# One program for preparation, attention and feed-forward, with identity products in the preparation

### Which function is being tuned?

```python
def layer0(x, cond, P, W, b):
    U, _ = jnp.linalg.qr(P)                       # 288 x 64
    R = expm(skew(silu(cond) @ W.T + b))          # 64 x 64 for each of 32 batches
    z = einsum('btn,nd->btd', x, U)
    return x + einsum('btd,nd->btn', einsum('btd,bde->bte', z, R) - z, U)

def layer1(x, c, ...):
    mod = silu(c) @ ada_w.T + ada_b               # six parts, the two gates through tanh
    h = modulate(rmsnorm(x, g1), scale_msa, shift_msa)
    q, k, v = heads(h @ qkv_w.T + qkv_b)
    q, k = rmsnorm(q, qg) * 18 ** -0.5, rmsnorm(k, kg)
    o = softmax(q @ k.T) @ v
    x = x + gate_msa * (o @ proj_w.T + proj_b)
    h2 = modulate(rmsnorm(x, g2), scale_mlp, shift_mlp)
    return x + gate_mlp * (gelu(h2 @ fc1_w.T + fc1_b) @ fc2_w.T + fc2_b)
```

### What does the change do?

All three stages become one block. The basis products 0 to 3 stay at the end of the preparation, and 4 to 15 are issued in attention's first three slots; their copies too. Attention's constants are set up in the preparation. The first pair's front (`head`) is issued inside attention's last two slots. The last batch's projection (`last`) is issued inside the first feed-forward slot. PSUM banks are shared between the stages, and UT, BD, part of the hidden values and one of the pair inputs lie in the space of the attention probabilities. Waits stand where one stage takes over space of another. `busy` issues four products of the identity into a bank that nothing reads, in steps 0 to 3 and 13 to 19, and at four places of the inversion.

```diff
-VALUES, EXPM, MODULATION = (4, 10), 20, (46, 53)
+VALUES, EXPM, MODULATION, SETUP = (4, 10), 20, (46, 53), 12
...
-        UT = sb("UT", [128, W])
+        UT = keep["pt"][:, 1].rearrange("p e k t -> p (e k t)")[:, 0:W]
...
-        BD = sb("BD", [128, 16, 128])
-        XY = sb("XY", [128, 16, 2, D])
...
-        ps = [ctx.enter_context(nc.psum_tensor(f"prep{i}", [128, 512], F32)) for i in range(8)]
-        XW, GA, MISC, EP = ps[0], ps[1:3], ps[3], ps[4:8]
+        EP = [keep["scores"][i // 2][:, i % 2] for i in range(4)]
+        XW, GA, MISC = keep["heads_out"], keep["ring"][0:2], keep["ring"][2]
...
+            nc.gpsimd.memset(id16[:], 0.0)
+            nc.gpsimd.memset(stk[:], 0.0)
+            nc.gpsimd.memset(va[0][:], 0.0)
+            nc.gpsimd.memset(va[1][:], 0.0).then_inc(setup_pool, 1)
+            pool.wait_ge(setup_pool, 1)
+            nc.gpsimd.affine_select(out=id16[:], in_=id16[:], compare_op=ALU.not_equal, fill=1.0, base=0,
+                                    pattern=[[-1, 128]], channel_multiplier=1)
+            nc.gpsimd.memset(va[0][:, :, :, HD:HD + 1], 1.0)
+            nc.gpsimd.memset(va[1][:, :, :, HD:HD + 1], 1.0)
+            nc.gpsimd.memset(stk[:, :, 0:H, 3 * HD:3 * HD + 2], 1.0).then_inc(setup_pool, 1)
+            pool.wait_ge(setup_pool, 2)

             def split(k, turned):
...
-            for q in range(0, 16, 2):
+
+            def basis(q):
+
                 act.wait_ge(g_mm, q + 1)
                 nc.scalar.activation(keep["G"][:, q], EP[q % 4][:, 0:W], ACT.Copy).then_inc(g_act, 1)
...
+            def setup(n):
+
+                if n == 0:
+                    dve.wait_ge(setup_in, 32)
+                    nc.vector.tensor_tensor(gk[:, 2:3], gk[:, 0:1], gk[:, 1:2], ALU.mult).then_inc(setup_dve, 1)
+                elif n == 1:
+                    dve.wait_ge(setup_dve, 1)
+                    nc.vector.tensor_scalar(gk[:, 3:4], gk[:, 2:3], -1.0, None, ALU.mult).then_inc(setup_dve, 1)
+                elif n == 2:
+                    dve.wait_ge(setup_dve, 2)
+                    nc.vector.tensor_scalar(gk[:, 2:3], gk[:, 3:4], gk[:, 2:3], -HEAD_NORM, ALU.max, ALU.mult).then_inc(setup_dve, 1)
+                elif n == 3:
+                    nc.vector.tensor_scalar(gv[:, :, 0, :], gk[:, None, 0:1].broadcast_to([128, 2, H]), RS, None, ALU.mult)
+                else:
+                    nc.vector.tensor_scalar(gv[:, :, 1, :], gk[:, None, 1:2].broadcast_to([128, 2, H]), RS * HEAD_NORM, None, ALU.mult)
...
+                if 0 <= s - SETUP < 5:
+                    setup(s - SETUP)
...
+            def busy():
+
+                for _ in range(4):
+                    nc.tensor.matmul(EP[3][:, 0:128], ident[:], ident[:], start=True, stop=True)
...
+                elif not VALUES[0] <= s < VALUES[1] + KT:
+                    busy()
...
+                if k == 4:
+                    pe.wait_ge(ev_sb, UNITS)
+                if k > 3:
+                    busy()
...
+            busy()
...
+            def basis(q):
+
+                if q >= 4:
+                    pe.wait_ge(g_act if q % 2 == 0 else g_dve, q // 2 - 1)
+                nc.tensor.matmul(EP[q % 4][:, 0:W], BD[:, q], UT, start=True, stop=True).then_inc(g_mm, 1)
+
             pe.wait_ge(inv_sb, 11)
             pe.wait_ge(inv_act, 7)
             for k in range(KT):
                 mm = nc.tensor.transpose(XW[0:R, D * k:D * k + D], UT[0:D, R * k:R * k + R], ident[0:D, 0:D])
             inv.inc(mm)
             pe.wait_ge(et_sb, CH)
-            for q in range(16):
-                if q >= 4:
-                    pe.wait_ge(g_act if q % 2 == 0 else g_dve, q // 2 - 1)
-                nc.tensor.matmul(EP[q % 4][:, 0:W], BD[:, q], UT[:], start=True, stop=True).then_inc(g_mm, 1)
+            basis(0)
+            return basis
...
@@ attention, sync @@
+                if fixed(m, 2):
+                    sp.wait_ge(g_dve, 1)
+                elif fixed(m, 4):
+                    sp.wait_ge(g_act, NP // 2)
+                    sp.wait_ge(g_dve, NP // 2)
                 sp.dma_start(xs[p][:], io["x"][s].rearrange("o r k t -> (o r) k t")).then_inc(x_in[p], 16)
+                if fixed(m, 0):
+                    sp.wait_ge(g_act, 1)
                 for d in range(2):
...
+                if fixed(centre, B):
+                    head()
+
+            sp.wait_ge(ready, 2)
+            sp.dma_start(keep["b1"][:], io["b1"]).then_inc(keep["b1_in"], 16)
             slots(sp, B, 3, 2, body)
-            sp.wait_ge(pair_in, 96)
-
...
@@ attention, scalar @@
+            def body(batch, centre):
+                if fixed(centre, B):
+                    head(0)
                 exponential(batch(-1), 2)
                 squares(batch(1), 1)
+                if fixed(centre, -1):
+                    basis(12)
+                    basis(14)
                 exponential(batch(-1), 3)
...
+                if fixed(centre, B):
+                    head(1)
                 z_out(batch(2))
+                if fixed(centre, -2):
+                    basis(4)
+                    basis(6)
...
+                if fixed(centre, -2):
+                    basis(8)
+                    basis(10)
+                if fixed(centre, B):
+                    head(2)
+
+            basis(0)
+            basis(2)
             nc.scalar.preload_act_table_set("natural_log_exp_and_others")
-            act.wait_ge(setup_pool, 3)
-            slots(act, B, 2, 2, body)
+            act.wait_ge(ready, 2)
+            slots(act, B, 2, 2, body, end=1)
+
+            def last():
+                normalised_high((None, B - 1))
...
@@ attention, vector @@
+                if fixed(centre, -2):
+                    for q in range(9, 16, 2):
+                        basis(q)
...
+                if fixed(centre, B - 1):
+                    head(0)
...
+                if fixed(centre, B - 1):
+                    head(1)
...
+            basis(1)
+            basis(3)
+            dve.wait_ge(ready, 2)
+            basis(5)
+            basis(7)
+            slots(dve, B, 2, 1, body, end=1)
...
@@ attention, tensor @@
+                if fixed(m, 0) and hp == 0:
+                    pe.wait_ge(g_act, NP // 2)
+                    pe.wait_ge(g_dve, NP // 2)
...
                 from_basis(batch(2), centre)
+                if fixed(centre, -2):
+                    for q in range(8, 12):
+                        basis(q)
                 scores(batch(0), 1)
...
                 square_sum(batch(2), centre)
+                if fixed(centre, -2):
+                    for q in range(12, 16):
+                        basis(q)
                 values(batch(0), 1)
+                if fixed(centre, B - 1):
+                    pe.wait_ge(tr_sb, at((None, B - 1), 4, 2))
+                    head()
                 scores(batch(0), 5)
                 scores(batch(0), 6)
                 to_basis(batch(3), centre)
+                if fixed(centre, -3):
+                    for q in range(4, 8):
+                        basis(q)
                 project(batch(-1), 0, centre)
                 scores(batch(0), 7)
                 values(batch(0), 2)
                 project(batch(-1), 1, centre)
                 values(batch(0), 3)
+                if fixed(centre, B - 1):
+                    pe.wait_ge(keep["ms_sb"], 1)
                 project(batch(-1), 2, centre)
                 qkv(batch(2), 0, 0, centre)

-            pe.wait_ge(setup_pool, 3)
-            slots(pe, B, 3, 1, body)
+            for q in range(1, 4):
+                basis(q)
+            pe.wait_ge(ready, 2)
+            slots(pe, B, 3, 1, body, end=1)
+
+            def last():
+                for k in range(KT):
+                    project((None, B - 1), k, (None, B))
+
+            return last
...
@@ mlp @@
+        SS, H1 = keep["ring"][1], [keep["scores"][j // 2][:, j % 2] for j in range(3)]
+        Y = [keep["scores"][1][:, 1], keep["heads_out"], keep["ring"][0]]
...
+            def head():
+                sp.wait_ge(keep["av_mm"], 4 * B)
+                for p in range(2):
+                    sp.wait_ge(keep["x2_out"][p], 48)
+                load((None, 1))
...
+            def head(n):
+                fr = (None, 0)
+                if n == 0:
+                    act.wait_ge(keep["qkv_mm"], 4 * B)
+                    act.wait_ge(keep["low_sb"], B)
+                    act.wait_ge(keep["stk_sb"], B)
+                    squares(fr)
+                elif n == 1:
+                    roots(fr)
+                else:
+                    for k in range(6):
+                        high(fr, k)
+                    act.wait_ge(keep["b1_in"], 16)
...
+                if fixed(centre, 0):
+                    hidden(mid, 5)
+                    last()
...
+            def head(n):
+                fr = (None, 0)
+                if n == 0:
+                    mean_square(fr)
+                else:
+                    newton_step(fr)
+                    for k in range(6):
```

(131 more changed lines are left out.)

222 lines of the change are left out of this document (100 added, 122 removed).

### What did one profiled run look like?

One profiled execution on the slowest core, in us unless ns is written; L12 is line 12 of the kernel. 1 busy time (PEld: TensorE's weight loads), 2 busy tenths in 40 slices (PEclk: granted clock), 3 DMA queues, 4 the chain that ended last, 5 costly groups with the idle time before them and its releaser, 6 DMA issues. The chain is left out here.

```text
span 1387.5 us, 33319 instructions
## 1 busy us (share of the span) xinstructions
PE 1263.5 (91%) x11703; PEld 716.5 (52%) x11703; DVE 1032.2 (74%) x2358; ACT 888.2 (64%) x1761; POOL 299.5 (22%) x342
## 2 busy tenths in 40 slices
PE   7799757999999999999999998559999999999997
PEld 3688424555555555555555554324444444444443
DVE  4578447988999999999899897336676667666672
ACT  4567226877877878778778777435555555655652
POOL 1357311211121122112112210001212121212111
PEclk9999858999999999999999999859999999999999
DMA  7521021232232332322322312211111211121111
GB/s 173 132 60 48 25 69 46 74 113 81 88 110 66 103 99 69 111 93 74 111 84 83 112 63 79 67 37 43 43 43 43 84 42 42 42 75 50 42 43 35
DMA packets 71153, 100.43 MB, mean 72 GB/s; under 512 B 20272, under 2 KB 49104, under 8 KB 70992
## 3 DMA queue, kind: packets, MB, share of 16 engines
q1 hardware_dynamic: 70976, 97.57, 22.7%
q10 hardware_dynamic: 112, 1.99, 0.6%
HBM read 57.06 MB, written 23.07 MB: 58 GB/s over the span
## 5 line engine op out<-in xcount | busy, mean ns | idle before, releaser
L938 ACT ACTIVATE pt<-scores 128x1024 f32<-128x1024 f32 x256 | 263.1, 1030 | 143.3 <-PE scores L1378 141.8
L1553 ACT ACTIVATE g<-hidden,b1s 128x512 f32<-128x512 f32 x144 | 98.5, 686 | 131.2 <-PE hidden L1694 130.6
L1352 PE MATMUL ring<-wh,hha 128*128 128x432 f16 x384 | 136.9, 357 | 32.1 <-DVE hha L1129 30.8
L1694 PE MATMUL hidden<-hh,wh 128*128 128x512 f16 x432 | 152.0, 382 | 9.9 <-DVE hh L1634 9.2
L1641 DVE CAST gh<-g 128x512 f16<-128x512 f32 x144 | 71.4, 496 | 117.9 <-ACT g L1553 117.3
L1390 PE MATMUL heads_out<-pt,va 128*32 128x256 f32 x2048 | 138.5, 388 | 2.1 <-ACT OT L947 2.1
L1643 DVE TENSOR_TENSOR gl<-g,gh 128x512 f16<-128x512 f32 x144 | 115.3, 801 | 4.9
L1402 PE MATMUL ring<-oh,wh 128*128 128x256 f16 x384 | 107.5, 280 | 10.9 <-DVE ol L1235 10.9
L1694 PE MATMUL hidden<-hl,wh 128*128 128x512 f16 x288 | 110.2, 383 | 0.0
L1694 PE MATMUL hidden<-hh,wl 128*128 128x512 f16 x288 | 110.1, 382 | 0.0
L1705 PE MATMUL down<-gh,wh 128*128 128x512 f16 x288 | 109.3, 380 | 0.0
(11 more groups left out here) (256 smaller groups left out, 2922.1 us busy)
## 6 DMA issues: line engine op xcount, KB each, us to landing
recs<-recs_d SPq DMA_DIRECT2D x128, 128.0 KB, 2.7
xs<-x_in SPq DMA_DIRECT2D x32, 384.0 KB, 3.3
x1k<-x SPq DMA_DIRECT2D x32, 384.0 KB, 2.9
x_d<-x2s SPq DMA_DIRECT2D x32, 384.0 KB, 2.4
xp<-x_d SPq DMA_DIRECT2D x16, 768.0 KB, 4.7
y_out<-ys SPq DMA_DIRECT2D x32, 256.0 KB, 2.7
Gb<-G SPq DMA_DIRECT2D x64, 96.0 KB, 3.1
space<-weights_in SPq DMA_DIRECT2D x20, 276.0 KB, 2.8
```

The source lines that it names most:

```text
L938: nc.scalar.activation(pt[hp % 4][:].rearrange("p e k t -> p (e k t)"), SP[hp % 2][:].rearrange("p e n -> p (e n)"), ACT.Exp).then_inc(p_s ...
L1352: mm = nc.tensor.matmul(o[:, 0:432], x[p][:, k, 128 * t:128 * t + 128], w[:, k, c], start=(n == 0), stop=(n == 6))
L1553: nc.scalar.activation(g[j % 3][:], H1[j % 3][:], ACT.Gelu_apprx_tanh, bias=b1[:, j:j + 1], scale=1.0 / WS).then_inc(g_sb, 1)
L1694: mm = nc.tensor.matmul(H1[j % 3][:], w[:, k, c], x[:, k], start=(n == 0), stop=(n == 6))
```

### How fast was the old version?

| | |
|---|---|
| time, median of 3 | 1383.04 us (1382.81 to 1383.62) |
| profiled execution | 1389.27 us, span 1387.5 us |
| mean granted clock of TensorE | 0.966 |
| PE / DVE / ACT / POOL busy | 91% / 74% / 64% / 22% of the span |
| preparation | 0 to about 168 us |
| attention | about 168 to 911 us |
| feed-forward | about 911 to 1387 us |

### What happened to the run time?

New time over old: 0.9693, so faster.

The changed kernel takes 1342.29 us in the median of four executions (1330.48 to 1344.22), against 1382.92 us before: a ratio of 0.9693, 95% interval 0.9634 to 0.9751. The execution that was profiled took 1343.43 us, with a span of 1341.7 us and a mean granted clock of 0.965.

The account below looks back on a forecast made before the run. The prediction left the long loops unchanged and sought the gain in waits at the two handovers, with a loss in the preparation: 1383 - 8.5 - 28 + 2 = 1348.5 us. It predicted 1348 us, range 1338 to 1358.

Parts of the forecast that it names:

- Second handover: Attention to feed-forward: front started near 877 us ends two or three us after attention's last product; 28 of 35.2 us go.
- First handover: Preparation to attention: attention's first product near 161 us, 14.5 us earlier, about 6 us given back; 8.5 us remain.
- The give-back of "about 6 us": Attention's start-up: four moved products precede the product back from the basis, four copies the mean square; about 6 us lost.
- Identity products: Preparation, eleven steps and four places of the inversion: about 1.0 us each, warmer products may return part; 2 us loss.
- The way to the other side: Attention and feed-forward loops, some 1100 us, slow by 4%: 44 us lost against 34.5 won, 1393 us; chance of slower 0.03.

Follow-up runs that it names:

- a short execution of the changed kernel: Profiled execution when the changed kernel was run again, nothing changed; span 1335.5 us, U ready at 144.3 us.
- the longer execution of the changed kernel: The execution of the changed kernel profiled with the result, nothing changed; 1343.43 us, U ready at 155.8 us.

### Why was the prediction right, and where it missed?

The prediction gave 1348 us in a range of 1338 to 1358; 1342.3 was measured. **The main cause of the gain is the second handover's order of issue:** the first pair's normalisation (the front) and the last batch's projection, each a chain that TensorE had to wait for, now lie under other products. In the traces TensorE's way from the last scores of attention to the first hidden product fell from 41.5 to 7.2 us, and 3.2 us came back for the projection inside the feed-forward stage. With that order alone undone the kernel took 1368.3 us (ratio to the kernel before 0.9845 against 0.9679), and the way was 34.0 us again. With all new orders and the identity products undone, and only the meeting points gone (where all engines wait for each other between two stages) and the constants set up early, 16 us of the gain were left (ratio 0.9885, 0.9863 to 0.9908).

- **Second handover, forecast 28 us.** The step was that the front, started inside the last slot, would end two or three us behind TensorE's last product of attention, with the 36 products of the projection costing 4 us elsewhere. This was right, place and mechanism. TensorE waited 2.08 us, so 33.1 of its 35.2 us between attention's last product and the first hidden one went, and the feed-forward stretch grew by 3.2 us: 29.9 us. Another 1.2 us were not in the sum: some of attention's last products had run at the lower clock before (6.3 us from the last scores to the end of the last product, now 5.1; the granted clock was 0.87 from 870 to 900 us). The forecast did not separate the meeting point from the order: it is the order that does about 23 us. Some 7 to 8 us went with the meeting point. The front's first product on TensorE stands 0.6 us behind the projection instead of 6.0 and takes 1.1 us instead of 2.1, the latter by the clock.
- **First handover, forecast 8.5 us.** The start at 161 us was right (160.88), but the first product of q, k and v came 11.0 us earlier (10.8 counted from U), and not for the reason given. The step that missed is that the moved products were taken as part of the gain, at a start-up of unchanged pace. They bring next to nothing: with all sixteen put back at the end of the preparation, attention started 10.0 us behind U instead of 5.1, and yet the first product of q, k and v came 22.3 us behind U, with them moved 22.6, before 33.4. The give-back of "about 6 us" was near the truth as the price of the moved products, 5.2 us (17.46 us of start-up with them, 12.25 without). It measured 3.6 against the kernel before because the start-up itself was 1.6 us shorter (13.88 us before), which its products at the higher clock account for. The gain is that the load of the first input and the set-up of constants no longer stand behind the last copy and the meeting point, 7.3 us from 168.17 to 175.48, and that the basis products and the start-up ran at the higher clock: 10.59 us for the sixteen against 12.10 before. Where the clock was low behind U, in the two kernels without the identity products, the moved products brought 3.4 us, as sixteen in a row then took 13.20 us. How the 7.3 us divide between meeting point and constants is open.
- **Identity products, forecast a loss of 2 us.** This step failed. It priced them as work, 1.0 us each time, and looked for a clock to win only at 130 to 160 us, where the record shows 0.83; before 140 us the record shows 1.00. But products of one shape between 60 and 80 us took 428 ns each in the kernel before, and 280 ns in a short execution of the changed kernel, at 2.4 GHz: the preparation had run at the lower level until about 80 us. With the identity products TensorE goes to the higher level at about 40 us; where it stays there, U is ready at 144.3 us instead of 155.8. Where it falls back, the products cost time in the factorisation (last step at 138.7 us against 136.9 without them, and 142.3 against 138.0 in the kernel before) and return 0.9 us in the inversion behind it. Alone in the kernel before, over twelve executions, the median fell by 6 us (ratio 0.9938, 0.9909 to 0.9968). In the changed kernel, the medians with and without them are 1340.4 and 1344.4 us, with overlapping intervals, so their mean effect there is not settled; their effect on the spread is, 15.5 us with and 3.2 us without.
- **The way to the other side** was that the loops would slow by 4%. From first to last scores it is 668.6 us before and 666.3 after; the feed-forward stretch grew by the projection alone. It did not happen.

The total missed by 6 us, and every term erred to the same side. The traces show 45.8 us where the forecast had 34.5; of the difference, 3.6 us lie in attention's slots, and the traced execution of the kernel before was 6 us above its median. The time lies in the range because the large term, the second handover, had its mechanism right; for the other two the number came near without it, which is luck.

Every trace here starts at the lower clock, and with the identity products it goes up at about 10 us (the same pair of small products then takes 0.28 us instead of 0.42), where in the kernel before it stays low. It is down again by 17 to 30 us, and goes up anew at about 40. The Trainium skill, in "TensorE: Matmul & The Clock Gate", Part 1, says that the lower clock is the default and that activity releases it. That agrees with these traces, but not with the longer execution of the changed kernel: from 50 to 80 us TensorE's rows are busy 5.00 us of every 5 (with ends that are modelled) and the clock stays at 0.50. The same part warns that the trace's clock events can be unreliable and should be cross-checked; the granted 1.00 over 428 ns products is such a case.

### What carries over to other kernels?

Where two stages meet, look for the chain that the busiest engine has to wait for on each side, and issue it inside the neighbour's last or first slot; taking the meeting points away and setting constants up early brought 16 us without that, where the whole change brought 41 to 46. Before moving work out of a handover, ask whether what follows is a chain on the way to the next long stretch: work put into such a chain in program order can take back what it had advanced (here 5.2 us against 4.9). Read TensorE's clock from the durations of like products at two times, not from the record alone, before calling a stretch warm.

### What did the runs show of the hardware?

- The record of the granted clock shows 1.00 from the start to the first change that it holds. In the kernel before, and in the changed one without identity products, it shows 1.00 up to 140 us, while products of one shape take 428 ns between 60 and 80 us, against 280 ns at the higher level. So the mean clock of kernels with and without such products can't be compared: without them it was 0.983 at 1344.4 us, with them 0.974 at 1337.2 us.
- A program with the same instructions can settle in one of two courses: the clock that rose at about 40 us either stays up, or drops by 50 us and does not rise for 30 us, although TensorE has hardly a gap in its rows. In the kernel before with the identity products alone, five of twelve executions were about 8 us or more shorter than the other seven; that these are of the first kind is inferred from their higher mean clock, as none of them was profiled.
- Of two executions of one program, the granted clock was down behind a short wait in one and not in the other: at the first handover it was 0.50 behind 3.32 us of idle time and 1.00 behind 2.78 us, and the same products behind it took 6.6 us against 3.7.
